# The embedding product of a token tower: two stacked split passes in place of plain float32

### Which function is being tuned?

```python
def _L0_tok_ref(input_ids, w1, b1, w2, b2, w3, b3, wo, bo, impulse_scale):
    ...
    x = jnp.sin(OMEGA_0 * (jnp.einsum('blh,oh->blo', x, w3) + b3))
    out = (jnp.einsum('blh,eh->ble', x, wo) + bo) * impulse_scale      # 64 -> 256
    active = (jnp.sum(bits, axis=-1, keepdims=True) > 0).astype(jnp.float32)
    return out * active

h = _L0_tok_ref(x, ...)
h = h + _L0_attn_ref(_layernorm(h, axis=-1), ...)
h = h + _L0_ffn_ref(_layernorm(h, axis=-1), ...)
```

### Which lines change?

The stationary operand of the embedding product now has 128 rows: in `xhl` one half of the partitions holds the upper part of the sines and the other half the lower part, against `w_hh`, the upper part of the weights twice. A second pass multiplies the upper part with two rows of ones (`xhb`) by the lower part of the weights with the bias (`w_lb`). Both passes run in `fp32r`, 256 columns each. ScalarE writes the upper parts (two copies), VectorE the lower part (`sines_lo`), and GpSimd forms the weights' parts once at the start. The float32 weights and the bias are loaded twice each, the arena is laid out more tightly, and the load of `w1`, staged where the sine layers keep their turns, waits until these are done.

```diff
-        for name, size in (("h", 1024), ("x", 1024), ("x2", 1024), ("xn", 1024), ("x3", 512),
-                           ("h3", 2048), ("gvd", 3072), ("seg", 512), ("th", 1024),
-                           ("frac", 2048), ("quant", 2048), ("grid", 3072)):
+        for name, size in (("h", 1024), ("x", 1024), ("x2", 1024), ("xn", 1024), ("h3", 2048), ("gvd", 3072), ("seg", 512), ("th", 1024),
+                           ("frac", 1024), ("quant", 2048), ("grid", 3072)):
...
-        st_w1 = place["frac"]
+        st_w1 = place["h3"]
...
+        def sine_rows(parity, pair_):
+
+            half = slice(parity * HID, (parity + 1) * HID)
+            src = sines3[half, pair_] if isinstance(pair_, int) else sines3[half, bass.ds(pair_, 1), :].rearrange("p o n -> p (o n)")
+            return half, src
...
-            sp.dma_start(wemb[0:HID + 1, :], w_emb).then_inc(loads["small"], 16)
+            for n in range(2):
+                sp.dma_start(wemb[n * HID:(n + 1) * HID, :], w_emb[0:HID]).then_inc(loads["small"], 16)
+            for n in range(2):
+                sp.dma_start(bo_rows[n:n + 1].bitcast(F32), w_emb[HID:HID + 1]).then_inc(loads["small"], 16)
...
+                if name == "w1":
+                    sp.wait_ge(s_tok_y, 3 * NPAIR)
...
-            nc.gpsimd.memset(x3[HID:HID + 1, :], 1.0).then_inc(s_const, 1)
+            nc.gpsimd.tensor_scalar(xhb[HID:HID + 2, :], expo[HID:HID + 2, 0:1].broadcast_to([2, CH]), 0.0, 1.0, ALU.mult,
+                                    ALU.add).then_inc(s_const, 1)
...
+            rounded(w_hh[:], wemb[:]).then_inc(s_wemb, 1)
...
+            nc.gpsimd.tensor_tensor(w_lb[0:HID], wemb[0:HID], w_hh[0:HID].bitcast(F32), ALU.subtract).then_inc(s_wemb, 1)
...
             def embed(c):
-                wait(pe, x3_rdy, c, 1)
+                wait(pe, x3_rdy, c, 2)
+                wait(pe, x3_lo, c, 1)
                 for t in range(NT):
-                    mm = pe.matmul(rowb[t // 2][:, t % 2 * D:(t % 2 + 1) * D], x3[0:HID + 1, t * P:(t + 1) * P],
-                                   wemb[0:HID + 1, :], start=True, stop=True)
+                    dst, cols = rowb[t // 2][:, t % 2 * D:(t % 2 + 1) * D], slice(t * P, (t + 1) * P)
+                    pe.matmul(dst, xhl[:, cols], w_hh[:], start=True, stop=False)
+                    mm = pe.matmul(dst, xhb[0:HID + 2, cols], w_lb[0:HID + 2, :], start=False, stop=True)
...
-                        pe.wait_ge(loads["small"], NSMALL)
+                        pe.wait_ge(s_wemb, 5)
...
-                nc.scalar.activation(x3[0:HID, :], src, ACT.Copy).then_inc(x3_rdy[0], 1)
+                nc.scalar.activation(xhl[half], src, ACT.Copy).then_inc(x3_rdy[0], 1)
+                nc.scalar.activation(xhb[0:HID], src, ACT.Copy).then_inc(x3_rdy[0], 1)
...
+            def sines_lo(c, parity, pair_):
+
+                wait(dve, x3_rdy, c, 1)
+                half, src = sine_rows(parity, pair_)
+                V.tensor_tensor(xhl[(1 - parity) * HID:(2 - parity) * HID], src, xhl[half].bitcast(F32),
+                                ALU.subtract).then_inc(x3_lo[0], 1)
+
             for n in range(3 * NPAIR):
 
                 j = n % NPAIR
+                if n == 2 * NPAIR + 2:
+                    sines_lo(0, 0, 0)
...
                         if f == 2 and active(first, 0):
                             first_norm()
+                        if f == 3 and active(first, 0):
+                            sines_lo(i + 1, 1 - parity, pair_ if parity == 0 else (pair_ + 1) % NPAIR)
...
                         lo_parts(i, t1_hi, xta, t1_lo)
+                        sines_lo(i + 1, 1 - parity, pair_)
                         split_lo(1, st_gu, wgu, 0)
```

More of the change, by code:

```diff
@@ L69, in sem @@
             return ctx.enter_context(nc.semaphore(name))
-        arena = sb("arena", [P, 18432])
+        arena = sb("arena", [P, 16896])
         place = {}
         used = 0
-        for name, size in (("h", 1024), ("x", 1024), ("x2", 1024), ("xn", 1024), ("x3", 512),
-                           ("h3", 2048), ("gvd", 3072), ("seg", 512), ("th", 1024),
-                           ("frac", 2048), ("quant", 2048), ("grid", 3072)):
+        for name, size in (("h", 1024), ("x", 1024), ("x2", 1024), ("xn", 1024), ("h3", 2048), ("gvd", 3072), ("seg", 512), ("th", 1024),
+                           ("frac", 1024), ("quant", 2048), ("grid", 3072)):
             place[name] = arena[:, used:used + size]
@@ L84, in tower @@
         xn = rows(place["xn"])
-        x3 = place["x3"]
         h3 = place["h3"].rearrange("p (b t d) -> p b t d", b=2, d=D)
@@ L96, in tower @@
         st_gu = place["grid"]
-        st_out = arena[:, 9728:9728 + 1536]
-        st_w1 = place["frac"]
+        st_out = arena[:, 9216:9216 + 1536]
+        st_w1 = place["h3"]
         st_w2 = place["quant"]
-        assert used == 18432 and 512 + 4096 + 2048 + 3072 == 9728
+        assert used == 16896 and 4096 + 2048 + 3072 == 9216
         bits_i = arena[0:2 * BITS, 0:2048].bitcast(I32)
@@ L111, in tower @@
         wt1 = wt1[0:2 * BITS]
+        bo_rows, bo_hi = (arena[HID:HID + 2, n * D:(n + 1) * D] for n in range(2))
+        bo_hi = bo_hi.bitcast(F32R)
         sines3 = sb("sines3", [P, NPAIR, CH])
+        xhb, xhl = (sb(f"emb_{n}", [P, CH], F32R) for n in ("hi_one", "hi_lo"))
+        w_hh, w_lb = (sb(f"wemb_{n}", [P, D], F32R) for n in ("hi_hi", "lo_bias"))
         xt = [sb(f"xt_{s}", [P, KD, CH], F32R) for s in ("a_hi", "a_lo", "b_hi", "b_lo")]
@@ L168, in tower @@
         s_vecs = sem("biases_scaled")
+        s_wemb = sem("emb_weights_split")
         s_tok_mm = sem("tok_mm")
@@ L190, in tower @@
         x3_rdy, h_rdy, t1_hi, gvd_th, sq_rdy, t3_hi = (stage(n, k) for n, k in (
-            ("x3_rdy", 1), ("h_rdy", 1), ("t1_hi", KD), ("gvd_th", NG), ("sq_rdy", 1),
+            ("x3_rdy", 2), ("h_rdy", 1), ("t1_hi", KD), ("gvd_th", NG), ("sq_rdy", 1),
             ("t3_hi", KD)))
@@ L205, in tower @@
             ("q_rdy", 2), ("y_rdy", 2)))
+        x3_lo = stage("x3_lo", 1)
         sw_lo_last = stage("sw_lo_last", 1)
@@ L325, in _ @@
             sp.wait_ge(stored[0], 16 * (NCH + 2))
-        NIDS, NTOKLOAD, NSMALL = 16 * 2, 16 * 2, 16 * 3
+        NIDS, NTOKLOAD, NSMALL = 16 * 2, 16 * 2, 16 * 6
         @block.gpsimd
@@ L340, in _, with rounded @@
             pool.wait_ge(s_const, 6)
-            nc.gpsimd.memset(x3[HID:HID + 1, :], 1.0).then_inc(s_const, 1)
+            nc.gpsimd.tensor_scalar(xhb[HID:HID + 2, :], expo[HID:HID + 2, 0:1].broadcast_to([2, CH]), 0.0, 1.0, ALU.mult,
+                                    ALU.add).then_inc(s_const, 1)
+            def rounded(out_, in_):
+                return nc.gpsimd.tensor_scalar(out_, in_, 1.0, 0.0, ALU.mult, ALU.add)
+            pool.wait_ge(s_const, 7)
+            pool.wait_ge(loads["small"], NSMALL)
+            rounded(w_hh[:], wemb[:]).then_inc(s_wemb, 1)
+            pool.wait_ge(s_wemb, 1)
+            rounded(bo_hi, bo_rows.bitcast(F32)).then_inc(s_wemb, 1)
+            pool.wait_ge(s_wemb, 2)
+            nc.gpsimd.tensor_tensor(w_lb[0:HID], wemb[0:HID], w_hh[0:HID].bitcast(F32), ALU.subtract).then_inc(s_wemb, 1)
+            pool.wait_ge(s_wemb, 3)
+            nc.gpsimd.tensor_tensor(w_lb[HID:HID + 2], bo_rows.bitcast(F32), bo_hi.bitcast(F32),
+                                    ALU.subtract).then_inc(s_wemb, 1)
+            pool.wait_ge(s_wemb, 4)
+            rounded(w_lb[HID:HID + 1], bo_rows[0:1].bitcast(F32)).then_inc(s_wemb, 1)
+            pool.wait_ge(s_wemb, 5)
             def decay(c, k):
@@ L614, in take_sines @@
                 wait(act, emb_mm, c, 2, behind=1)
-                half = slice(parity * HID, (parity + 1) * HID)
-                src = sines3[half, pair_] if isinstance(pair_, int) else sines3[half, bass.ds(pair_, 1), :].rearrange("p o n -> p (o n)")
-                nc.scalar.activation(x3[0:HID, :], src, ACT.Copy).then_inc(x3_rdy[0], 1)
+                half, src = sine_rows(parity, pair_)
+                nc.scalar.activation(xhl[half], src, ACT.Copy).then_inc(x3_rdy[0], 1)
+                nc.scalar.activation(xhb[0:HID], src, ACT.Copy).then_inc(x3_rdy[0], 1)
             def hi_parts(c, mm, dst, done):
@@ L833, in fraction @@
             def fraction(c, b):
-                V.tensor_scalar(frac[:, b], quant[:, b], SEG - 1, None, ALU.bitwise_and).then_inc(frac_rdy[0], 1)
+                V.tensor_scalar(frac[:, b % 4], quant[:, b], SEG - 1, None, ALU.bitwise_and).then_inc(frac_rdy[0], 1)
             def interpolate(c, b):
@@ L845, in interpolate @@
                 wait(dve, frac_rdy, c, b + 1)
-                V.scalar_tensor_tensor(out=g[:, 1], in0=g[:, 1], scalar=QUANT / SEG, in1=frac[:, b], op0=ALU.mult,
+                V.scalar_tensor_tensor(out=g[:, 1], in0=g[:, 1], scalar=QUANT / SEG, in1=frac[:, b % 4], op0=ALU.mult,
                                        op1=ALU.mult).then_inc(prod_rdy[0], 1)
```

### What did one profiled run look like?

One profiled execution on the slowest core, in us unless ns is written; L12 is line 12 of the kernel. 1 busy time (PEld: TensorE's weight loads), 2 busy tenths in 40 slices (PEclk: granted clock), 3 DMA queues, 4 the chain that ended last, 5 costly groups with the idle time before them and its releaser, 6 DMA issues.

```text
span 534.3 us, 8296 instructions
## 1 busy us (share of the span) xinstructions
PE 505.8 (95%) x2728; PEld 424.0 (79%) x2728; DVE 423.1 (79%) x843; ACT 318.4 (60%) x588; POOL 173.4 (32%) x172
## 2 busy tenths in 40 slices
PE   7967999999999999999899999999899999999985
PEld 4335688678998898888798898888798898888974
DVE  6765775579886888769977888779977888789696
ACT  4875433388547673667428674667437764675193
POOL 1041653145324452144324442144324442233000
PEclk8988999999999999999899999999899999999997
DMA  8500000000001000100001000100001000100011
GB/s 262 182 2 0 0 1 0 1 0 2 2 0 41 0 2 2 39 2 0 0 0 40 0 0 1 39 2 0 0 0 40 0 0 1 39 1 0 2 41 39
DMA packets 7869, 10.47 MB, mean 20 GB/s; under 512 B 733, under 2 KB 6942, under 8 KB 7838
## 3 DMA queue, kind: packets, MB, share of 16 engines
q1 hardware_dynamic: 7838, 10.12, 5.8%
HBM read 5.93 MB, written 4.19 MB: 19 GB/s over the span
## 4 chain that ended last, share of the span: by engine, by line
PE 70%; DVE 17%; issue 6%; ACT 4%; POOL 1%; DMA 1%; DVEq 0%; SPq 0%; POOLq 0%; ACTq 0%
PE bank L452 42%; PE bank L486 10%; PE bank L475 10%; PE bank L445 3%; PE bank L432 2%; DVE arena L846 2%; DVE arena L841 2%; DVE arena L909 2%; DVE arena L851 2%; PE bank L581 1%; PE bank L437 1%; DVE wf_lo L819 1%; DVE arena L890 1%; DVE arena L861 1%; DVE bank L857 1%
## 5 line engine op out<-in xcount | busy, mean ns | idle before, releaser
L352 POOL TENSOR_TENSOR sw_lo<-arena,sw_hi 128x512 fp32r<-128x512 f32 x40 | 54.9, 1371 | 107.5 <-ACT sw_hi L702 107.5
L452 PE MATMUL bank<-xt_a_hi,wgu_hi 128*128 128x512 f32 x192 | 76.5, 398 | 1.6 <-DVE arena L909 1.3
L452 PE MATMUL bank<-xt_a_hi,wgu_lo 128*128 128x512 f32 x192 | 75.1, 391 | 0.0
L452 PE MATMUL bank<-xt_a_lo,wgu_hi 128*128 128x512 f32 x192 | 74.8, 389 | 0.0
L745 ACT ACTIVATE arena<-bank,vecs 128x512 int16<-128x512 f32 x64 | 43.6, 685 | 34.9 <-PE bank L452 34.0
L636 ACT ACTIVATE ffn<-arena 128x512 fp32r<-128x512 int16 x64 | 39.2, 625 | 37.4 <-DVE arena L851 37.4
L475 PE MATMUL bank<-wout_hi,sw_hi 128*128 128x256 f32 x192 | 55.6, 290 | 5.0 <-DVE sw_lo L922 3.7
L695 ACT ACTIVATE arena<-bank 128x512 f32<-128x512 f32 x48 | 28.7, 597 | 49.0 <-PE bank L452 41.7
L486 PE MATMUL bank<-wf_hi,ffn 128*128 128x256 f32 x224 | 55.1, 285 | 0.4 <-ACT ffn L636 0.4
L475 PE MATMUL bank<-wout_hi,sw_lo 128*128 128x256 f32 x192 | 55.0, 287 | 0.0
L475 PE MATMUL bank<-wout_lo,sw_hi 128*128 128x256 f32 x192 | 54.8, 286 | 0.0
(11 more groups left out here) (110 smaller groups left out, 1258.7 us busy)
## 6 DMA issues: line engine op xcount, KB each, us to landing
out<-arena SPq DMA_DIRECT2D x7, 512.0 KB, 2.9
arena<-f_w SPq DMA_DIRECT2D x2, 1024.0 KB, 13.0
arena<-w_gu SPq DMA_DIRECT2D x1, 1536.0 KB, 8.2
arena<-w_gvd SPq DMA_DIRECT2D x1, 768.0 KB, 4.8
arena<-w_out SPq DMA_DIRECT2D x1, 768.0 KB, 9.9
out<-arena SPq DMA_DIRECT2D x2, 256.0 KB, 2.1
arena<-ids SPq DMA_DIRECT2D x2, 128.0 KB, 3.4
arena<-w_sine SPq DMA_DIRECT2D x1, 192.0 KB, 3.6
```

Source lines behind the costliest of these rows:

```text
L352: nc.gpsimd.tensor_tensor(sw_lo[:, f % RA], th[:, f % 2], sw_hi[:, f % RA].bitcast(F32), ALU.subtract).then_inc(sw_lo_rdy[0], 1)
L452: mm = pe.matmul(dst, lhs, rhs, start=n == 0, stop=n == len(terms) - 1)
```

### How fast was the old version?

| | |
|---|---|
| median of 3 runs | 537.6 us (536.31 to 537.82) |
| the profiled execution's own time | 536.09 us |
| its span in the trace | 534.3 us |
| TensorE (PE) busy | 505.8 us, 95% |
| VectorE (DVE) busy | 423.1 us, 79% |
| ScalarE (ACT) busy | 318.4 us, 60% |
| GpSimd (POOL) busy | 173.4 us, 32% |
| chain that ended last | PE 70%, DVE 17%, issue 6%, ACT 4% |

### What happened to the run time?

The kernel now needs 1.2% more time.

The changed kernel took 544.22 us (median of 4 runs, 543.56 to 545.49) against 537.71 us of the kernel before on the same chip: a ratio of 1.0125, 95% interval 1.011 to 1.014. It is slower by 6.5 us, where 533.8 us were forecast.

The account below looks back on a forecast made before the run. TensorE was taken to set the pace in the looped chunks. From 537.6 us, less 4.7 for the shorter product, plus 0.6 for the start and 0.3 for the loop's subtraction, came 533.8 us, range 531.8 to 536.2.

Parts of the forecast that it names:

- the price of the loop's subtraction: One 64x512 VectorE subtraction per chunk, in VectorE's fullest stretch: mostly absorbed by idle time, 0.3 us allowed in all.
- The slack: VectorE idles 1.21 us before the stage's last lower part, which should take most of the added subtraction.
- The size: The subtraction added on VectorE in each loaded iteration was taken to last some 0.7 us.
- The gain on TensorE: Embedding product in split form: about 0.78 us given back per chunk, 4.7 us over chunks 2 to 7.
- The start: Before the loop, ScalarE and VectorE form the chain; the added copy there costs about 0.6 us.
- The second copy of ScalarE: One more 64x512 copy per chunk; twin of the copy at 21.69 us on the start's chain, about 0.6 us.
- The rounding on GpSimd: Rounding work added on GpSimd: falls in time that GpSimd has free, no cost counted.
- Chunks 0 and 1: Embedding products outside the six counted chunks: start chain and 6.49 us of VectorE weight preparation set the time; no gain.
- the later load of `w1`: Weight load made later: ScalarE wants it only at 49.00 us, so it should hide.
- The strongest way to the other side: Subtraction unabsorbed in seven loaded iterations: 4.9 us plus the start's 0.6, about 538.4 us; no separate chance, slower overall 0.04.

### Why was the prediction wrong?

The forecast was 533.8 us; the change took 544.22 us, against 537.71 us before, a ratio of 1.0125 (1.011 to 1.014).

**Main cause.** One subtraction of 64x512 on VectorE, added to each iteration in the gate/up stage, costs more than the faster product gives. With that subtraction left out of the loop the kernel took 535.81 us; with it moved behind the first product of the scan's inputs, 535.69 us; and the kernel before, with nothing but such a subtraction added at this place, took 544.62 us, against 537.73 us without. The work is the same in the two places, so what it costs is where it stands. These are the lengths of the looped iterations in the four traces, from one embedding product's start to the next, in us:

| iteration | before | changed | changed, no subtraction in the loop | before, subtraction added |
|---|---|---|---|---|
| 2 | 57.49 | 57.15 | 57.13 | 59.27 |
| 3 | 57.51 | 58.54 | 56.70 | 59.33 |
| 4 | 62.14 | 63.88 | 61.10 | 61.94 |
| 5 | 57.50 | 58.58 | 56.70 | 59.33 |
| 6 | 62.02 | 63.92 | 62.44 | 63.53 |

**The step that failed: the price of the loop's subtraction.** The prediction read that VectorE idles 1.21 us ahead of its last lower part in the stage, said that this "should take most of another 0.7 us", and allowed 0.3 us for all iterations. The measured price is about 8.4 us (544.22 against 535.81). Three things were wrong in the step.

- The slack. Of the 1.21 us, 0.69 were the hand-over: VectorE's result goes to ScalarE, whose operation of 0.63 us makes the upper part that VectorE waits for. Only 0.52 us could be filled, as the changed trace shows, in which VectorE idles 0.69 us there while ScalarE had waited 0.76 us for VectorE.
- The size. The subtraction takes 0.69 us by itself, but 1.76 or 1.77 us in iterations 3, 5 and 7, where it starts while GpSimd runs a subtraction on memory. It also pushes a later int16 operation of VectorE under the next GpSimd subtraction, 1.38 us in place of 0.28. In iteration 3 VectorE's last operation ahead of the hand-over began at 199.65 in place of 196.26 us, which is 2.9 us later once the 0.45 us are taken off by which the stage itself lay later. VectorE's slack took 0.5 us of it, the time in which TensorE still had other work 0.7 us, and TensorE went on 1.8 us later, after a wait of 1.62 us where it had not waited. Less the 0.78 us that the product gives back this makes 1.0 us, and the iteration lengthened by 1.03. Where the subtraction took its bare 0.69 us and nothing was stretched, in iteration 2 of the changed kernel, it cost nothing (57.15 us with it, 57.13 without); with a stretched one in the same iteration the kernel before went from 57.49 to 59.27 us. The Trainium skill, SBUF — State Buffer, section "SBUF: two separate sides", says that a port pair shared by VectorE and GpSimd goes to whichever instruction starts first and is locked for the whole of it, where VectorE's has two memory inputs (and GpSimd's reads memory too) or runs in a two-port mode. By that rule the trace agrees: the subtraction began 0.08 us after GpSimd's and ended 0.55 us after its end, 1.76 us for 0.69.
- The stage. The slack was read from one iteration, the third, and carried to all. Iterations 4 and 6 have none: in iteration 4 of the kernel before TensorE already waited 0.74 and 1.83 us for the lower parts, since VectorE was busy almost throughout the stage. Iterations 4 and 6 lengthened by 1.74 and 1.90 us. In iteration 4 the subtraction accounts for 0.83 us of this; 0.58 us are a longer gap of VectorE early in the iteration, which every other trace has too, with and without the subtraction. The page's 95% of TensorE hid this, being an average, and so did the one iteration that was looked at.

**The gain on TensorE: right in size, not in reach.** 0.78 us a chunk was forecast and 1.97 - 1.19 = 0.78 us measured, from the first pass of the embedding to the second product behind it. That six chunks would hand it on, 4.7 us, was too much. With the loop's subtraction gone, iterations 3, 5 and 7 are each 0.8 us shorter than before, and iteration 2 is 0.36 us shorter; why it keeps only half is open. In iterations 4 and 6 the gain does not get through: VectorE starts on the gate/up stage only after a gap at the loop's back edge, 4.75 to 4.98 us behind the embedding's start in all six traces, with the plain product and with the split one. With the loop's subtraction gone, putting the plain float32 product back cost 1.8 us (537.58 against 535.81), though these two medians are uncertain by about that much.

**The start: right in kind, too small.** The second copy of ScalarE was to cost 0.6 us; 0.52 us of delay come in there (from 0.82 to 1.34 us). The rounding on GpSimd was said to fall in time that it has free. GpSimd had that time, but VectorE had not: between 7.8 and 11.8 us its operations stretch beside it, one from 0.41 to 0.93 us, and the first sine comes 1.54 us late. Of this 0.82 us remain when the copies begin. Chunk 2 then begins 1.56 us late; in the traces of the three other kernels with the new start it is 1.87 to 2.63 us. VectorE's timeline of the changed kernel shows the stretching:

```profile
8.40 0.86 DVE L815 TENSOR_TENSOR arena<-arena,bitmask 32x512 int32<-32x512 int32 x1
9.30 0.83 DVE L819 TENSOR_SCALAR arena<-arena 32x512 f32<-32x512 int32 x1
10.06 0.93 DVE L837 TENSOR_SCALAR arena<-arena 128x512 f32<-128x512 f32 x1
```

and GpSimd beside it:

```profile
8.81 1.03 POOL L369 TENSOR_TENSOR wemb_lo_bias<-wemb,wemb_hi_hi 64x256 fp32r<-64x256 f32 x1
9.93 0.79 POOL L371 TENSOR_TENSOR wemb_lo_bias<-arena 2x256 fp32r<-2x256 f32 x1
```

**What held.** Chunks 0 and 1 gave nothing, and the later load of `w1` hid. The second copy of ScalarE cost nothing in iterations 3, 5 and 7, which are 0.8 us shorter than before with both copies in place; in iterations 4 and 6 no run separates it. The strongest way to the other side was named: VectorE setting the pace in the seven loaded iterations. It was priced at 538.4 us with a bare 0.7 us each, and given far too small a chance.

What stays open: how the 8.4 us divide between the subtraction's own 0.69 us, the stretching beside GpSimd and the clock was read from single traces, not isolated by a run.

### What carries over to other kernels?

Before work is added to an engine that is not the busiest, read every iteration of the stage where it lands, and ask in each who ends last there; one iteration with slack says nothing of the next. Idle time that ends with another engine's reply is not all slack: take off what the reply itself needs. Count a VectorE operation on two memory operands, or a fast int16 one, with the GpSimd operation that may run beside it. A subtraction needed only at the end of the iteration belongs where VectorE waits anyway: here that alone made the change 2.0 us faster than the kernel before (ratio 0.9974, 0.9953 to 0.9995), in place of 6.5 us slower.

### What did the runs show of the hardware?

**Stretched operations beside GpSimd.** VectorE's 64x512 subtraction took 0.69 or 1.76 us, and its 512-column int16 operation 0.28 or 1.38 us, depending on whether they ran beside a GpSimd subtraction, which took 1.3 us alone and 1.72 us where the int16 operation met it. A small shift in time decides it: with the subtraction on 32 rows added to the kernel before, iteration 2 had a stretched one of 1.75 us, and the changed kernel had 0.69 us there.

**A gap at the loop's back edge.** VectorE's timeline around the start of iteration 4 in the kernel before:

```profile
232.79 0.68 DVE L851 SCALAR_TENSOR_TENSOR arena<-arena 128x512 int16<-128x512 f32 x1
235.76 0.69 DVE L909 SCALAR_TENSOR_TENSOR arena<-arena,bank 128x512 f32<-128x512 f32 x1 [2.28 <-ACT arena L695]
...
238.05 1.08 DVE L866 BATCH_NORM_STATS2 st<-arena 128x6 f32<-128x256 f32 x3 [0.47 <-issue]
```

and in the changed kernel:

```profile
235.04 0.68 DVE L896 SCALAR_TENSOR_TENSOR arena<-arena 128x512 int16<-128x512 f32 x1
238.03 0.69 DVE L954 SCALAR_TENSOR_TENSOR arena<-arena,bank 128x512 f32<-128x512 f32 x1 [2.30 <-issue]
...
240.55 1.41 DVE L911 BATCH_NORM_STATS2 st<-arena 128x6 f32<-128x256 f32 x4 [1.04 <-issue]
```

The gap is 2.28 and 2.30 us, though ScalarE's result was there at 234.96 (234.36 + 0.60) and at 236.45 us (235.85 + 0.60), 0.8 and 1.6 us ahead of the start. VectorE's start moved by 2.27 us, as its last operation had (2.25 us), and TensorE's shorter product could not bring it forward. The label "waited for ScalarE" in the first trace misleads. In all six traces the gap stands in iterations 4 and 6, 2.24 to 2.46 us long. The Trainium skill, Runtime: NRT & Kernel Launch, section "Instruction fetch mechanics", says that a taken branch to code outside the window held stalls the engine while it is fetched; a gap of nearly one length at this place fits, but no run here took the branch away. The second gap, 0.47 us in iteration 4 before (0.37 in iteration 6), is 0.79 to 1.04 us in the traces of all five other kernels; its cause is open too.

**The clock in iterations 4 and 6.** Around TensorE's waits in the gate/up stage its granted clock could fall to 0.50 of full, the 1.2 GHz level. These are iteration 4 of the changed kernel, of the kernel before, and of the changed kernel without the loop's subtraction (busy windows of the traces, from the moment the output product went on: start and end, length, then PE, PEld, DVE, ACT and POOL busy, the granted clock, and the last two columns for DMA):

```profile
263.90:267.00 3.10, 3.09 (x13) 3.04 (x14) 3.03 (x6) 0.11 (x1) 0.00 (x0) 0.50 0.00 0
260.15:263.25 3.10, 3.10 (x15) 2.91 (x16) 3.03 (x5) 0.20 (x1) 0.00 (x0) 0.62 0.00 0
262.00:265.10 3.10, 3.10 (x19) 2.82 (x20) 3.03 (x6) 0.10 (x1) 0.00 (x0) 1.00 0.00 0
```

In these 3.1 us the trace counts 13, 15 and 19 products of TensorE. From there to the next embedding it was 33.19, 32.96 and 31.34 us. In the six traces the clock fell in nine of the twelve iterations 4 and 6, and this stretch then took 32.9 to 33.5 us; where it stayed full it took 31.3 to 31.4. So a fall costs 1.5 to 2.1 us. The traced execution of the kernel before had it in both iterations, as the changed kernel's had, so it explains only 0.2 and 0.5 us between these two. The waits alone do not decide it: in the kernel before TensorE had stood 0.74 and 1.83 us and the clock fell; without the loop's subtraction it had stood 1.98 and 1.93 us and the clock stayed full. One such fall more or less is as large as the differences of 1.8 and 2.0 us between medians above; that it makes the spread of single executions (534.8 to 538.5 us for the kernel before) is likely, but not shown.
